# Second graph layer of a two-layer kernel: G stationary, 8-bit adjacency moving, four row blocks at once

## The edit

The operands of the aggregation change places: G becomes stationary (128 features at a time, in a high and a low half), and the bytes of the adjacency move, four blocks (two pairs) at once, so that a result has the features on its partitions and 512 nodes on its columns. There are eight groups of four blocks, and each has the same form. ScalarE and VectorE split a result into two f16 halves; these are the stationary operands of the linear, six f16 matmuls a block against three terms of W. The self loop is added to the diagonal of the bytes before they are stored. The output rows of a group are stored after the reload of its buffers. The diff is cut to the parts that matter (declarations and semaphores are left out):

```diff
@@ -122,10 +126,10 @@
 
         G = hT.rearrange("p s k n -> p (s k n)").rearrange("p (j d) -> p j d", d=2 * D)
         AT = M.rearrange("p b n -> p (b n)").bitcast(U16).rearrange("p (a n) -> p a n", a=AB)
-        AT8 = M.rearrange("p b n -> p (b n)").bitcast(F8).rearrange("p (a n two) -> p a n two", a=AB, two=2)
-        hm = A[:, 0, 0:D]
-        hmT = A[:, 0, D:2 * D].rearrange("p (k n) -> p k n", k=KD)
-        th = A[:, 0, 2 * D:3 * D]
+        AT8 = M.rearrange("p b n -> p (b n)").bitcast(F8).rearrange("p (a n) -> p a n", a=AB)
+        hm16 = A[:, 0, :].bitcast(F16).rearrange("p (b s k n) -> p b s k n", b=2, s=2, k=KD)
+        hm16_rows = hm16.rearrange("p b s k (c r l) -> p b s k c l r", c=2, l=2)
+        th = A[:, 1, 2 * D:4 * D].rearrange("p (b d) -> p b d", b=2)
         obuf = A[:, 1, 0:2 * D].rearrange("p (b d) -> p b d", b=2)
 
         edge_sb = PT[:, 0, :].bitcast(F32)[:, 0:KD * D].rearrange("p (k d) -> p k d", k=KD)
...
@@ -146,7 +150,9 @@
         EA, EB = E[0], E[1]
         S4 = [E[2][:, 0:CH], E[2][:, CH:PC]] + [o[:, :] for o in O]
 
-        HT_BANK, LIN_BANK = E[0][:, 0:CH], E[0][:, CH:PC]
+        DEG_BANK = E[0][:, 0:CH]
+        HB = [[E6[:, (2 * b + k) * CH:(2 * b + k + 1) * CH] for k in range(KD)] for b in range(2)]
+        LIN = [E[2][:, b * CH:b * CH + D] for b in range(2)]
 
 
         w_loaded = sem("w_loaded")
...
@@ -251,7 +259,7 @@
 
             def store_pair(i, dest):
 
-                sp.wait_ge(u_ready, 2 * (i + 1))
+                sp.wait_ge(diag_added, i + 1)
                 sp.sem_inc(sp_passed, 1)
                 sp.dma_start(dest, U[:, :]).then_inc(u_stored, 16)
 
...
@@ -323,15 +331,24 @@
                 sp.wait_ge(y_ready, j + 1)
                 sp.dma_start(dest, obuf[:, b, :]).then_inc(stored[b], 16)
 
-            with sp.Fori(0, NB - 4 * AB + 1, 2 * AB) as j0:
-                for k in range(2 * AB):
-                    j = j0 + k
-                    if k % 2:
-                        sp.wait_ge(ag_done, j + 1)
-                        sp.sem_inc(sp_passed, 1)
-                        load_transposed(k // 2, adj8[bass.ds(j0 * (P // 2) + (AB + k // 2) * P, P), :])
-                    store_row(j, k % 2, out_rows[bass.ds(j, 1)].rearrange("a p d -> (a p) d"))
-            for j in range(NB - 2 * AB, NB):
+            def reload(g, c, source):
+                sp.wait_ge(ag_done, g + 1)
+                sp.sem_inc(sp_passed, 1)
+                load_transposed(c, source)
+
+            for g in range(2):
+                for c in range(2):
+                    reload(g, 2 * g + c, pair_rows(AB + 2 * g + c))
+            for j in range(4):
+                store_row(j, j % 2, out_rows[j])
+            with sp.Fori(1, NQ - 4, 2) as g0:
+                for q in range(2):
+                    for c in range(2):
+                        reload(g0 + q + 1, 2 * q + c, adj8[bass.ds((g0 + q + 1) * 2 * P + (AB + c) * P, P), :])
+                    for j in range(4):
+                        store_row(4 * (g0 + q) + j, j % 2,
+                                  out_rows[bass.ds(4 * (g0 + q) + j, 1)].rearrange("a p d -> (a p) d"))
+            for j in range(NB - 4 * 3, NB):
                 store_row(j, j % 2, out_rows[j])
             for b in range(2):
                 sp.wait_ge(stored[b], 16 * (NB // 2))
...
@@ -458,63 +475,57 @@
             product(NB - 2, 0, with_degrees=True)
             product(NB - 1, 1)
 
-            def hm_transpose(j):
-                pe.wait_ge(hm_ready, j + 1)
+            def linear(j, c):
+
+                if not (isinstance(j, int) and j < 2):
+                    pe.wait_ge(lin_biased, j - 1)
+                for n, (k, s, m) in enumerate((k, s, m) for k in range(KD) for s, m in ((0, 0), (0, 1), (1, 2))):
+                    last = nc.tensor.matmul(LIN[c % 2], hm16_rows[:, c // 4, s, k, c % 4 // 2, c % 2, :],
+                                            w16[:, m, k, :], start=(n == 0), stop=(n == 3 * KD - 1))
+                last.then_inc(lin_ready, 1)
+
+            def aggregate_tile(b, jj):
+
                 for k in range(KD):
-                    last = nc.tensor.transpose(HT_BANK[:, k * P:(k + 1) * P], hm[:, k * P:(k + 1) * P], ident[:, :])
-                last.then_inc(hmt_ready, 1)
-
-            def hm_linear(j, first=False):
-                pe.wait_ge(hmt_copied, j + 1)
-                if not first:
-                    pe.wait_ge(lin_biased, j)
-                for k in range(KD):
-                    last = nc.tensor.matmul(LIN_BANK[:, 0:D], hmT[:, k, :], w1T[:, k, :],
-                                            start=(k == 0), stop=(k == KD - 1))
-                last.then_inc(lin_ready, 1)
-
-            def aggregate_tile(c, jj):
-
-                return nc.tensor.matmul(O[c % 2][:, :], AT8[:, c // 2, jj * P:(jj + 1) * P, c % 2], G[:, jj, :],
-                                        start=(jj == 0), stop=(jj == NB - 1))
-
-            def aggregate(j, c, between):
-
-                if c % 2 == 0:
-                    pe.wait_ge(at_loaded[c // 2], 2 * (j - c) + 16)
-                pe.wait_ge(o2_read, j - 1)
-                pe.sem_inc(ag_passed, 1)
+                    for s in range(2):
+                        last = nc.tensor.matmul(
+                            HB[b][k], G[:, jj, s * D + k * P:s * D + (k + 1) * P],
+                            AT8[:, 2 * b:2 * b + 2, jj * 2 * P:(jj + 1) * 2 * P],
+                            start=(jj == 0 and s == 0), stop=(jj == NB - 1 and s == 1))
+                return last
+
+            def aggregate(g, b, early=False):
+
+                for c in range(2):
+                    pe.wait_ge(at_loaded[2 * b + c], 8 * (g - b) + 16)
+                if not early:
+                    pe.wait_ge(hb_split, 2 * (g - 1))
+                    pe.sem_inc(ag_passed, 1)
                 for jj in range(NB):
-                    last = aggregate_tile(c, jj)
-                    for at, i, first in between:
-                        if jj == at:
-                            hm_transpose(i)
-                        if jj == at + 4:
-                            hm_linear(i, first)
+                    last = aggregate_tile(b, jj)
+                    if jj == 6:
+                        pe.wait_ge(hb_split, 2 * g)
+                    if jj in (6, 12, 18, 24):
+                        linear(4 * (g - 1) + jj // 6 - 1, 4 * (1 - b) + jj // 6 - 1)
                 last.then_inc(ag_done, 1)
 
 
-            pe.wait_ge(o_read, NB - 1)
+            pe.wait_ge(w1_split, 1)
             pe.wait_ge(at_loaded[0], 16)
-            for jj in range(NB + LEAD):
-                if jj < NB:
-                    pe.wait_ge(g_split, jj + 1)
-                    last = aggregate_tile(0, jj)
-                if jj == NB - 1:
-                    last.then_inc(ag_done, 1)
-                if jj == LEAD:
-                    pe.wait_ge(o_read, NB)
-                if jj >= LEAD:
-                    last = aggregate_tile(1, jj - LEAD)
+            pe.wait_ge(at_loaded[1], 16)
+            for jj in range(NB):
+                pe.wait_ge(g_split, jj + 1)
+                last = aggregate_tile(0, jj)
             last.then_inc(ag_done, 1)
-            aggregate(2, 2, [(8, 0, True), (NB - 8, 1, False)])
-            for j in range(3, 2 * AB):
-                aggregate(j, j, [(8, j - 1, False)])
-            with pe.Fori(2 * AB, NB - 2 * AB + 1, 2 * AB) as j0:
-                for c in range(2 * AB):
-                    aggregate(j0 + c, c, [(8, j0 + c - 1, False)])
-            hm_transpose(NB - 1)
-            hm_linear(NB - 1)
+            aggregate(1, 1, early=True)
+            with pe.Fori(2, NQ - 3, 2) as g0:
+                for b in range(2):
+                    aggregate(g0 + b, b)
+            aggregate(NQ - 2, 0)
+            aggregate(NQ - 1, 1)
+            pe.wait_ge(hb_split, 2 * NQ)
+            for c in range(4):
+                linear(NB - 4 + c, 4 + c)
 
 
         @block.gpsimd
...
@@ -606,6 +617,10 @@
                                hT[:, :, :, bass.ds(i * P, P)].rearrange("p s k n -> p (s k) n")
                                ).then_inc(hi_staged, 1)
 
+            act.wait_ge(consts, 7)
+            for l in range(2):
+                nc.scalar.activation(diagonal[:, l, :], ident[:, :], ACT.Copy, scale=BYTE_ONE * 256.0 ** l
+                                     ).then_inc(diagonal_ready, 1)
             copy_group(0, 0, first=True)
             act.wait_ge(w_loaded, 96)
             nc.scalar.activation(edge16[:, 0, :, :], edge_sb, ACT.Copy, scale=EDGE_SCALE).then_inc(w_high, 1)
...
@@ -614,7 +629,8 @@
             nc.scalar.copy(b0_sb[:, :], O[0][:, 0:D])
             nc.scalar.copy(b1_sb[:, :], O[1][:, 0:D]).then_inc(bias_copied, 1)
             act.wait_ge(wt_ready, 1)
-            nc.scalar.copy(w1T[:, :, :], S4[0].rearrange("p (k n) -> p k n", k=KD)).then_inc(wt_copied, 1)
+            nc.scalar.activation(w16[:, 0, :, :], S4[0].rearrange("p (k n) -> p k n", k=KD), ACT.Copy,
```

(133 more changed lines are left out.)

## The computation

```python
N, D = 4096, 256
# layer 1: attention over the 0/1 adjacency
node_att = softmax(x @ node_w, axis=0)
h = x @ edge_w
edge_att = softmax(where(adj > 0, h @ h.T, NEG_BIG), axis=1)
x1 = layernorm(x + adj * (node_att * edge_att) @ (x @ weight) + bias)
# layer 2: normalised aggregation with self loops
A = adj + eye(N)
d = sum(A, axis=0) ** -0.5
Hm = (d[:, None] * A * d[None, :]) @ x1
out = layernorm(x1 + tanh(Hm @ W.T + b))
```

## Where the time went without the edit

| what | value |
|---|---|
| median of 3 runs | 1026.51 us (1026.32 to 1028.6) |
| the profiled execution: its time, its span | 1027.71 us, 1025.9 us |
| mean granted TensorE clock | 0.985 |
| busy: PE, DVE, ACT, POOL | 982.4, 768.9, 616.2, 160.6 us |
| first and last start of the aggregating matmuls (L478) | 754.6 us, 1009.3 us |
| transposing load of adj8 (L307): issue to landing, median | 6.9 us, x16 |
| store of 128 output rows (L324): issue to landing, median | 1.7 us, x32 |
| 785 to 1000 us: busy of PE, DVE, ACT in 215 us | 215.00, 120.86, 21.29 us |
| memset of colsum on POOL (L529), near the start | starts at 11.69 us, takes 3.50 us |

### Profiler output for the unedited kernel

One profiled execution on the slowest core, in us unless ns is written; L12 is line 12 of the kernel. 1 busy time (PEld: TensorE's weight loads), 2 busy tenths in 40 slices (PEclk: granted clock), 3 DMA queues, 4 the chain that ended last, 5 costly groups with the idle time before them and its releaser, 6 DMA issues.

```text
span 1025.9 us, 17499 instructions
## 1 busy us (share of the span) xinstructions
PE 982.4 (96%) x5192; PEld 521.2 (51%) x5192; DVE 768.9 (75%) x1994; ACT 616.2 (60%) x792; POOL 160.6 (16%) x495
## 2 busy tenths in 40 slices
PE   5996999999999999999999999999799999999994
PEld 3752555555555555555555555555455555555552
DVE  1767798988988889889897898888875555555554
ACT  3566788888787878887888888788551101001010
POOL 1001121222213212232123121321220000000000
PEclk9998999999999999999999999999999999999997
DMA  5258999988999899889998899989864342433200
GB/s 194 83 171 199 246 226 206 238 226 222 242 205 257 226 203 242 215 236 234 206 253 218 214 241 212 260 218 205 189 127 67 88 98 61 98 74 80 56 20 18
DMA packets 357873, 181.52 MB, mean 177 GB/s; under 512 B 334546, under 2 KB 347604, under 8 KB 347604
## 3 DMA queue, kind: packets, MB, share of 16 engines
q1 hardware_dynamic: 357844, 181.17, 72.4%
HBM read 76.29 MB, written 20.97 MB: 95 GB/s over the span
## 4 chain that ended last, share of the span: by engine, by line
PE 91%; DVE 2%; issue 2%; ACT 2%; SPq 1%; DMA 1%; POOL 0%; ACTq 0%; DVEq 0%; POOLq 0%
PE s_E L418 31%; PE s_O L478 22%; PE s_O L431 20%; PE s_O L433 10%; PE s_E L472 3%; PE s_E L360 2%; SPq L307 1%; PE s_O L368 1%; PE s_E L368 1%; PE s_E L348 1%; DVE s_junk L779 1%; PE s_E L464 1%; ACT s_negs L627 1%; ACT s_U L635 1%; DMA s_PT<-s_X 0%
## 5 line engine op out<-in xcount | busy, mean ns | idle before, releaser
L418 PE MATMUL s_E<-s_hT,s_hI 128*128 128x512 f16 x1536 | 338.5, 381 | 9.3 <-DVE s_piecemax L837 9.3
L431 PE MATMUL s_O<-s_sup,s_PT 128*128 128x512 f16 x1024 | 336.2, 381 | 2.3 <-DMA s_PT<-s_X 2.3
L433 PE MATMUL s_O<-s_sup,s_PT 128*128 128x256 f16 x1024 | 280.1, 274 | 0.0
L418 PEld LDWEIGHTS s_E<-s_hT,s_hI 128*128 128x128 f16 x1536 | 150.4, 98 | 189.0 <-DVE s_piecemax L837 8.3
L478 PE MATMUL s_O<-s_hT,s_M 128*128 128x512 f16 x1024 | 231.3, 380 | 0.0
L651 ACT ACTIVATE s_M<-s_M,s_negmax 128x1024 f32<-128x1024 f32 x128 | 145.5, 1137 | 58.4 <-DVE s_negmax L844 58.4
L779 DVE SCALAR_TENSOR_TENSOR s_junk<-s_A 128x1024 f16<-128x1024 f32 x128 | 163.8, 1280 | 0.0
L431 PEld LDWEIGHTS s_O<-s_sup,s_PT 128*128 128x128 f16 x1024 | 100.2, 98 | 124.2 <-issue 4.0
L478 PEld LDWEIGHTS s_O<-s_hT,s_M 128*128 128x128 fp8e4 x1024 | 100.0, 98 | 111.0
L837 DVE CUSTOM_DVE_ANT_0 s_M<-s_E,s_negs 128x1024 f32<-128x1024 f32 x128 | 156.3, 1222 | 0.0
L661 ACT ACTIVATE s_M<-s_M 128x1024 f16<-128x1024 f32 x96 | 101.5, 1057 | 65.2 <-DVE s_M L849 57.2
(11 more groups left out here) (118 smaller groups left out, 737.1 us busy)
## 6 DMA issues: line engine op xcount, KB each, us to landing
s_A<-in_adj_dram SPq DMA_DIRECT2D x64, 1024.0 KB, 5.2
adj<-s_U SPq DMA_DIRECT2D x16, 1024.0 KB, 8.2
s_PT<-in_x_dram SPq DMA_DIRECT2D x8, 512.0 KB, 3.5
s_x<-in_x_dram SPq DMA_DIRECT2D x1, 4096.0 KB, 16.7
out_dram<-s_A SPq DMA_DIRECT2D x32, 128.0 KB, 1.7
s_PT<-s_M SPq DMA_TRANSPOSE x96, 4.6
s_PT<-s_X SPq DMA_TRANSPOSE x32, 4.4
s_PT<-in_L_gnn_edge_w_dram SPq DMA_DIRECT2D x1, 256.0 KB
```

Of the source, the lines that this page charges most:

```text
L418: last = nc.tensor.matmul(E[w % NE][:, half * CH:(half + 1) * CH], hI[:, b, s, k, :], hT[:, m, k, col:col + CH], start=(n == 0), stop=(n = ...
L431: nc.tensor.matmul(O[b][:, :], PT[:, w, t * P:(t + 1) * P], sup[:, j, :], start=(j == 0), stop=False)
L433: last = nc.tensor.matmul(O[b][:, 0:D], PT[:, w, PC + t * P:PC + (t + 1) * P], sup[:, j, 0:D], start=False, stop=(j == NB - 1))
```

## On the chip

Run time went up by 7.2%.

The kernel became slower: 1101.61 us (median of 4 runs, 1100.55 to 1103.51) against 1027.32 us of before (4 runs, 1026.32 to 1028.6). The ratio is 1.072, 95% interval 1.0701 to 1.0739. The profiled execution has a span of 1100.6 us, 74.7 us more than before.

The account below looks back on a forecast made before the run. It took TensorE to bound the second layer and summed 1026.5 - 18 (TensorE's gain) + 13 (end) + 52 (stalls) + 5 (start and loop) to about 1079 us, range 1058 to 1096.

Parts of the forecast that it names:

- The direction and the cause: Whole kernel: slower, chance 0.91, because SyncE issues both transposing reloads before the preceding group's output stores.
- The stall: Second-layer aggregation: TensorE waits about 10.5 us for the split in five of eight groups, plus 52 us.
- the forecast path of 16.5 us: Behind a group's end: two transposing loads 9.5, store 2, tail 3.3, split 1.5 us; TensorE has work for 6.0.
- the lowered clock: TensorE after each stall: a lowered clock could add some time; no size given.
- The gain on TensorE: Second layer: six f16 matmuls a block replace transposes and f32 linear; TensorE's stretch 255 to about 237 us, minus 18.
- The end: After the last matmul: the last four blocks only then start their linear; 8.7 us become about 22, plus 13.
- a round of bias and tail: At the end, for the last group's blocks: four rounds of 3.7 us each.
- The start and the loop: First-layer weight copy and diagonal add lengthen the start and the loop: plus 5 us, partly a guess.
- The other side: Whole kernel: if stores are not held back, all stalls go, about 1022 us; chance of faster 0.05.

## Afterwards

### Why the prediction was wrong

The measured time is 1101.6 us; the prediction was 1079 us with a range that ended at 1096. The direction and the cause were forecast, the size was too small: a loss of 52.5 us was forecast and 74.3 us came (1101.6 against 1027.3 us of before).

The main cause of the slowdown is SyncE's new order. It issues two transposing reloads, each of which holds its queue for about 4.8 us, ahead of the output stores of the preceding rows; with two output buffers a tail of VectorE then waits for its store, the split of the group's result stands behind that tail, and TensorE stands still five times. With the stores issued ahead of the reload and nothing else changed the kernel took 1032.7 in place of 1101.6 us; with four output buffers and the order unchanged, 1032.4 us.

Point by point:

- **The stall, the step that failed.** The prediction took five stalls of 10.5 us, 52 us in all, and priced the work behind them as if the clock stayed up. The five were there, but they cost 310.1 - 239.5 = 70.6 us (the aggregation with them, and with the stores issued first). 56 us are idle time, 11.2 us each: the forecast path of 16.5 us behind a group's end measured 16.9 to 17.5 us, to the first matmul behind the stall. The other 14 us are nearly all the clock: from one linear to the next it took 8.4 to 8.6 us behind a stall and 5.84 us elsewhere, 13.5 us in sum. In the stall looked at finely the granted clock fell from 1.00 to 0.50, and 24 matmuls behind it took 7.33 in place of 5.18 us, the six matmuls of the linear 1.46 in place of 0.66. The prediction named the lowered clock as something that "could add some" and left it out of the sum. With matmuls added in the stalls whose results nobody uses, the kernel got 9.2 us faster (1092.4 us), though no path from a group's end to the linear became shorter by more than 0.2 us: the loss behind a stall is a cost of its own.
- **The gain on TensorE.** It was forecast at 18 us (255 to 237 us) and is 15.6 us: without stalls the aggregation takes 239.5 us. The step from one 512-column matmul to the next is 5.18 / 24 = 0.216 us, where the prediction took 0.213; over 1024 matmuls that is some 2.5 us. The rows it named do not give 0.213: their busy time over their count is 199.3 / 881 = 0.226 us, and the chain of the kernel before has 28 matmuls in 6.04 us, 0.216. The Trainium skill, in "TensorE: Matmul & The Clock Gate", section "Wait — 56ns, not 53.3ns?", gives 215.7 ns for such a step at the full clock, and the trace agrees with it.
- **The end.** The last group's four blocks were forecast to lengthen the end by 13 us; it is 12.3 us (16.2 to 28.5 us). The terms hold too: a round of bias and tail was taken at 3.7 us and takes 3.65 (bias adds at 1075.07, 1078.72 and 1082.37 us).
- **The start and the loop.** 5 us were taken for a later start and a longer first layer, partly as a guess; it is 7.4 us. About 4 us arise in the first 25 us (the first projection starts at 22.20 in place of 18.25 us), where ScalarE waits for the memsets before it makes the diagonal tile, and VectorE splits the second layer's weight only after a copy that comes late by that: with both moved, on top of the stores issued first, the kernel took 1027.7 in place of 1032.7 us. TensorE's wait for the last transposed piece grew from 2.3 to 5.0 us. The last store of adjacency bytes was issued at 730.97 in place of 724.00 us, 2.7 us later beyond the 4.3 us that the whole loop was late; whether the cause is the diagonal add, for which the store now waits, was not tried. The next transposed piece is issued behind that store and two reloads, and so 6.9 us later (744.89 in place of 737.97 us).
- **The other side.** The prediction named about 1022 us for the case that the stores are not held back; the kernel with the stores issued first took 1032.7 us. Most of the difference is a sum counted 4.5 us too low (its own terms, 1026.5 - 18 + 13 + 5, make 1026.5), a gain smaller by 2.4 us, and a start that is later by 8.7 us in that kernel where 5 were taken.

So the change of operands by itself gains nothing here: minus 15.6 on TensorE, plus 12.3 at the end, plus 7.4 ahead of it make plus 4.1 us, and with the stores issued first the kernel took 1032.7 against 1027.8 us of before. With the order mended and the start relieved the kernel is level with before (0.9998, interval 0.9988 to 1.0007).

### What to carry to other kernels

An engine that issues DMAs in order is a queue like any other. When a transfer that holds it (here 4.8 us) is put ahead of one that frees a buffer, follow who waits for that buffer, down to the bounding engine. A stall of TensorE that lasts long enough for its clock to fall is priced at its idle time plus the slower work behind it; here, with 11.2 us of idle time, that was a quarter more. When four blocks are done at once, the end grows by the tails of all four, and that can eat the gain of a better loop.

### What the runs showed of the hardware

- A transposing DMA of 128 rows of 4096 16-bit elements occupied SyncE's queue for 4.6 to 6.2 us, median 4.76, of the 6.9 us until it landed; a store of 128 KB occupied it for 0.33 us. The Trainium skill, in "DMA: Bandwidth & Descriptors", section "Issuing engines are not separate DMA queues", calls the time to initiate a DMA usually small relative to the DMA. For the stores that agrees (0.33 of 1.7 us); for these transposing loads the measurement differs (4.76 of 6.9 us), and two of them are 9.7 of the 16.9 us from a group's end to the matmuls behind the stall.
- After idle times of 0.3 to 1.1 us the matmuls behind ran at the full clock (5.34 us for 24), after 2.33 us they did not (6.87 us), and after 11 us the same 24 took 7.3 to 7.6 us. After the 2.33 us the granted clock was still 1.00 when TensorE began again, and fell to 0.50 within about the next microsecond.
- Moving the 8-bit adjacency against a 16-bit G took as long per 512-column matmul (0.216 us) as the other way round (28 in 6.04 us, 0.216 us).
